# Attention output of all four chunks in one group, with the transposed probabilities kept in place

**Trace summary.** The page is one execution under the profiler, slowest core; times in us unless marked ns, Lnnn a source line. Parts: engine busy times, 40 slices in busy tenths (PEclk is TensorE's granted clock), DMA queues, the critical chain, the costliest instruction groups (busy, mean ns, idle before and its releaser), DMA issues.

```text
span 1543.2 us, 35448 instructions
## 1 busy us (share of the span) xinstructions
PE 1534.4 (99%) x13220; PEld 1347.3 (87%) x13220; DVE 1079.5 (70%) x2187; ACT 901.5 (58%) x3147; POOL 120.9 (8%) x103
## 2 busy tenths in 40 slices
PE   9999999999999999999999999999999999999998
PEld 5898888998888988889988889888898888898887
DVE  5777677676776776766767767677667677676765
ACT  4565565565555655655656656556555565565566
POOL 0000000000000000000000000000000000000000
PEclk9999999999999999999999999999999999999999
DMA  6100010000000000000000000001000010001000
GB/s 216 44 21 22 27 34 34 20 20 27 34 34 25 18 32 27 34 34 20 20 27 34 34 20 20 34 27 34 34 20 20 27 34 34 20 20 34 28 16 28
DMA packets 40389, 49.84 MB, mean 32 GB/s; under 512 B 3888, under 2 KB 20272, under 8 KB 40368
## 3 DMA queue, kind: packets, MB, share of 16 engines
q1 hardware_dynamic: 38640, 49.29, 9.2%
q10 hardware_dynamic: 1728, 0.27, 0.1%
HBM read 32.77 MB, written 16.78 MB: 32 GB/s over the span
## 4 chain that ended last, share of the span: by engine, by line
PE 97%; ACT 1%; DVE 1%; DMA 1%; SPq 0%; issue 0%; DVEq 0%
PE banks L731 12%; PE banks L732 12%; PE banks L733 12%; PE banks L720 11%; PE banks L721 11%; PE banks L719 11%; PE banks L881 8%; PE banks L853 5%; PE banks L892 4%; PE banks L784 4%; PE banks L799 4%; PE banks L743 4%; DMA xs<-in_L_gnn_weight 1%; ACT probs L387 0%; DVE w_lo L609 0%
## 5 line engine op out<-in xcount | busy, mean ns | idle before, releaser
L387 ACT ACTIVATE probs<-probs,nmax 128x128 f32<-128x128 f32 x1024 | 396.6, 394 | 3.2 <-DVE nmax L576 3.1
L570 DVE SCALAR_TENSOR_TENSOR probs<-banks,mask_add 128x512 f32<-128x512 f32 x256 | 170.3, 686 | 106.7 <-PE banks L881 55.9
L387 ACT ACTIVATION_READ_ACCUMULATOR probs<-probs,nmax 128x1 f32 x1024 | 197.1, 193 | 0.0
L396 ACT ACTIVATE probsT<-banks 128x512 f32<-128x512 f32 x256 | 145.0, 595 | 80.6 <-PE banks L881 78.8
L584 DVE TENSOR_TENSOR probs<-probs,rsums 128x512 f32<-128x512 f32 x256 | 179.4, 701 | 8.7
L576 DVE TENSOR_REDUCE nmax<-probs 128x4 f32<-128x512 f32 x256 | 171.0, 679 | 0.0
L378 ACT ACTIVATE qT<-banks,bq 128x256 f32<-128x256 f32 x128 | 60.7, 475 | 172.5 <-PE banks L733 172.5
L293 POOL TENSOR_TENSOR rstd<-var_eps,minus_half 128x2 f32<-128x2 f32 x64 | 44.6, 696 | 1374.6 <-DVE var_eps L494 1374.6
L881 PE MATMUL banks<-ident,probs 128*128 128x128 f32 x1024 | 151.8, 276 | 0.3 <-DVE probs L584 0.3
L731 PE MATMUL banks<-hT_hi,wq_hi 128*128 128x256 f32 x512 | 149.7, 292 | 0.0
L731 PE MATMUL banks<-hT_hi,m_hi 128*128 128x256 f32 x512 | 147.2, 288 | 1.0 <-DVE m_lo L614 1.0
(11 more groups left out here) (97 smaller groups left out, 3773.6 us busy)
## 6 DMA issues: line engine op xcount, KB each, us to landing
x_in_sb<-in_x SPq DMA_DIRECT2D x32, 512.0 KB, 3.2
out_x<-xs SPq DMA_DIRECT2D x31, 512.0 KB, 2.8
adj_sb<-in_adj SPq DMA_DIRECT2D x32, 128.0 KB, 2.1
adjT_sb<-in_adjT SPq DMA_DIRECT2D x32, 128.0 KB, 2.3
probs<-in_L_gnn_wq SPq DMA_DIRECT2D x4, 256.0 KB, 5.5
probsT<-in_L_gnn_wk SPq DMA_DIRECT2D x4, 256.0 KB, 5.7
xs<-in_L_gnn_weight SPq DMA_DIRECT2D x1, 1024.0 KB, 9.0
probs<-in_L_gnn_Wk SPq DMA_DIRECT2D x1, 1024.0 KB, 5.3
```

The costliest lines, as they stand in the source:

```text
L387: last = nc.scalar.activation(probs[:, s, j], probs[:, s, j], ACT.Exp, bias=nmax[:, s, j:j + 1], accum_out=sums[:, s, j:j + 1])
L396: nc.scalar.activation(probsT[:, u % SLOTS].rearrange("p h q -> p (h q)"), banks[:, tr_bank[u]], ACT.Copy).then_inc(probsT_ready, 1)
L570: nc.vector.scalar_tensor_tensor(probs[:, s], banks[:, 0:HC, i * P:(i + 1) * P], SCALE, mask_b, ALU.mult, ALU.add).then_inc(score_masked, 1)
```

**Starting point.**

| what | before |
|---|---|
| time, median of 3 | 1547.61 us |
| time of the profiled execution | 1545.11 us |
| its span | 1543.2 us |
| TensorE matmul busy | 1534.4 us (99%) |
| VectorE busy | 1079.5 us (70%) |
| ScalarE busy | 901.5 us (58%) |
| TensorE in the chain of waits | 97% |
| TensorE clock, in all 40 slices | 9 tenths or more of full speed |

**Reference program.**

```python
h = relu(layernorm(x));  x = x + graph_layer(h, adj, weight, wq, wk)
h = relu(layernorm(x))
q, k, v = heads(h @ Wq + bq), heads(h @ Wk + bk), heads(h @ Wv + bv)
scores = where(mask == 0, -inf, q @ k^T / sqrt(32))
x = x + (softmax(scores) @ v) @ Wo + bo
```

**Change tried.**

`probs` and its row statistics get eight slots, one for each unit, and `probsT` goes: the transposed probabilities are copied from PSUM back over the probabilities they came from. `probs_v` of half 0 moves, for all pairs but the last, from mid-pair to the next step, directly ahead of half 1; the two halves' attention splits (`att_hi` on ScalarE, `att_lo` on VectorE) move with it. The masking of a unit now waits for the `probs_v` that last read its slot instead of the transposes of the unit four before. The weights staged at the start use the two halves of `probs`.

```diff
-        probs = sb("probs", [P, SLOTS, HC, P])
+        probs = sb("probs", [P, UNITS, HC, P])
...
-        probsT = sb("probsT", [P, SLOTS, HC, P])
...
             def copy_probsT(g, u):
-                if u == SLOTS:
-
-                    wait(act, pv_done, g, 2, 1)
+
                 wait(act, tr_done, g, UNITS, u + 1)
-                nc.scalar.activation(probsT[:, u % SLOTS].rearrange("p h q -> p (h q)"), banks[:, tr_bank[u]],
+                nc.scalar.activation(probs[:, u].rearrange("p h q -> p (h q)"), banks[:, tr_bank[u]],
                                      ACT.Copy).then_inc(probsT_ready, 1)
...
                 if prev:
+                    att_hi(g - 1, 0)
                     att_hi(g - 1, 1)
                 exp_scores(g, 0)
...
                 if more:
-                    att_hi(g, 0)
                     place_qk(n, 2)
...
-                wait(dve, tr_done, g, UNITS, u + 1 - SLOTS)
+                wait(dve, pv_done, g, 2, u // SLOTS - 1)
...
                 if prev:
+                    att_lo(g - 1, 0)
                     att_lo(g - 1, 1)
                 if more:
                     masks(n, 1 - parity)
...
-                att_lo(g, 0)
+                if not more:
+                    att_lo(g, 0)
...
                 scores(g, 0, more)
                 if prev:
+                    probs_v(g - 1, 0)
                     probs_v(g - 1, 1)
...
                 transpose_probs(g, 4, more)
-                probs_v(g, 0)
+                if not more:
+                    probs_v(g, 0)
                 transpose_probs(g, 5, more)
```

More of the change, by code:

```diff
@@ L90, in graph_layers_kernel @@
         kT = sb("kT", [P, C, PAIR, P])
-        probs = sb("probs", [P, SLOTS, HC, P])
-        nmax = sb("nmax", [P, SLOTS, HC])
-        sums = sb("sums", [P, SLOTS, HC])
-        rsums = sb("rsums", [P, SLOTS, HC])
-        probsT = sb("probsT", [P, SLOTS, HC, P])
+        probs = sb("probs", [P, UNITS, HC, P])
+        nmax = sb("nmax", [P, UNITS, HC])
+        sums = sb("sums", [P, UNITS, HC])
+        rsums = sb("rsums", [P, UNITS, HC])
         attT_hi = sb("attT_hi", [P, C, PAIR, P], F32R)
@@ L191, in wait @@
                 eng.wait_ge(semaphore, value)
-        wq0T_sb = probs[:].rearrange("p s h k -> p s (h k)")
-        wk0T_sb = probsT[:].rearrange("p s h k -> p s (h k)")
+        wq0T_sb = probs[:, 0:SLOTS].rearrange("p s h k -> p s (h k)")
+        wk0T_sb = probs[:, SLOTS:UNITS].rearrange("p s h k -> p s (h k)")
         stage = [wq0T_sb, wk0T_sb, xs[:].rearrange("p a b d -> p (a b) d")]
@@ L383, in exp_scores @@
             def exp_scores(g, u):
-                s = u % SLOTS
                 wait(act, max_ready, g, UNITS, u + 1)
                 for j in range(HC):
-                    last = nc.scalar.activation(probs[:, s, j], probs[:, s, j], ACT.Exp,
-                                                bias=nmax[:, s, j:j + 1], accum_out=sums[:, s, j:j + 1])
+                    last = nc.scalar.activation(probs[:, u, j], probs[:, u, j], ACT.Exp,
+                                                bias=nmax[:, u, j:j + 1], accum_out=sums[:, u, j:j + 1])
                 last.then_inc(exp_ready, 1)
             def copy_probsT(g, u):
-                if u == SLOTS:
-                    wait(act, pv_done, g, 2, 1)
                 wait(act, tr_done, g, UNITS, u + 1)
-                nc.scalar.activation(probsT[:, u % SLOTS].rearrange("p h q -> p (h q)"), banks[:, tr_bank[u]],
+                nc.scalar.activation(probs[:, u].rearrange("p h q -> p (h q)"), banks[:, tr_bank[u]],
                                      ACT.Copy).then_inc(probsT_ready, 1)
@@ L563, in mask_scores @@
             def mask_scores(g, parity, u):
-                s, i = u % SLOTS, u % SLOTS
+                i = u % SLOTS
                 b = u % PAIR
                 wait(dve, score_done, g, 2, u // SLOTS + 1)
-                wait(dve, tr_done, g, UNITS, u + 1 - SLOTS)
+                wait(dve, pv_done, g, 2, u // SLOTS - 1)
                 mask_b = mask_add[:, parity, b:b + 1].to_broadcast([P, HC, P])
-                nc.vector.scalar_tensor_tensor(probs[:, s], banks[:, 0:HC, i * P:(i + 1) * P],
+                nc.vector.scalar_tensor_tensor(probs[:, u], banks[:, 0:HC, i * P:(i + 1) * P],
                                                SCALE, mask_b, ALU.mult, ALU.add).then_inc(score_masked, 1)
             def row_max(g, u):
-                s = u % SLOTS
                 wait(dve, score_masked, g, UNITS, u + 1)
-                nc.vector.tensor_reduce(nmax[:, s], probs[:, s], AXIS.X, ALU.max,
+                nc.vector.tensor_reduce(nmax[:, u], probs[:, u], AXIS.X, ALU.max,
                                         negate=True).then_inc(max_ready, 1)
             def normalise(g, u):
-                s = u % SLOTS
                 wait(dve, exp_ready, g, UNITS, u + 1)
-                nc.vector.reciprocal(rsums[:, s], sums[:, s]).then_inc(rsum_ready, 1)
+                nc.vector.reciprocal(rsums[:, u], sums[:, u]).then_inc(rsum_ready, 1)
                 wait(dve, rsum_ready, g, UNITS, u + 1)
-                nc.vector.tensor_tensor(probs[:, s], probs[:, s],
-                                        rsums[:, s].rearrange("p (h a) -> p h a", a=1).to_broadcast([P, HC, P]),
+                nc.vector.tensor_tensor(probs[:, u], probs[:, u],
+                                        rsums[:, u].rearrange("p (h a) -> p h a", a=1).to_broadcast([P, HC, P]),
                                         ALU.mult).then_inc(probs_ready, 1)
@@ L880, in transpose_probs @@
                 for j in range(HC):
-                    last = nc.tensor.transpose(banks[:, tr_bank[u], chunk(j)], probs[:, u % SLOTS, j], ident[:])
+                    last = nc.tensor.transpose(banks[:, tr_bank[u], chunk(j)], probs[:, u, j], ident[:])
                 last.then_inc(tr_done, 1)
@@ L893, in probs_v @@
                                                     v[:, b, head * DH:(head + 1) * DH],
-                                                    probsT[:, i * PAIR + b, j], start=True, stop=True)
+                                                    probs[:, half * SLOTS + i * PAIR + b, j], start=True, stop=True)
                 last.then_inc(pv_done, 1)
@@ L915, in last_probs_v @@
                                                 v[:, b, head * DH:(head + 1) * DH],
-                                                probsT[:, (c * PAIR + b) % SLOTS, j], start=True, stop=True)
+                                                probs[:, c * PAIR + b, j], start=True, stop=True)
                 last.then_inc(pv_done, 1)
```

**After the run.** Slower: a run takes 0.69% more time than it did.

The changed kernel takes 1559.24 us (median of 4 runs, 1557.96 to 1559.57) against 1547.9 us before (median of 4; a run of 1548.2 us has joined the three above): ratio 1.0069, 95% interval 1.0057 to 1.0082. It is 11.3 us slower, and lies 0.7 us above the top of the predicted range.

What follows compares the result with a forecast made beforehand. TensorE was taken to bound the kernel: per pair 0.83 us added against about 0.6 gained, net 0.2 to 0.3 us, 6 to 9 us in 30 pairs. Predicted 1554.5 us, range 1549 to 1558.5.

Steps and rivals of the forecast that it cites:

- the removed group: Mid-pair on TensorE: taking out the first half's probabilities-times-V group was to remove 1.11 us per pair.
- the gain left after the wait: Last transposes of the pair: TensorE waits there for VectorE's normalised probabilities, so only about 0.6 us of 1.11 is gained.
- The added group: Start of the next pair: 32 matmuls in front of the second half's group add 0.83 us, paid in full.
- the entry and exit of one group: Start of the next pair: both halves' matmuls share one group, which saves 0.28 us; alone about 9 us over 31 pairs.
- the other way that the prediction named: Last transposes: VectorE's chain moves up, no wait, 0.28 to 0.37 us per pair saved, about 1538 us; faster given 0.17.
- the new layout: Eight slots and in-place copies: no cost stated; freed waits on old transposes help VectorE only where it then waits for TensorE.
- The net cost: Whole pair on TensorE: 0.2 to 0.3 us more per pair, 6 to 9 us in 30 pairs.
- The four more attention operations at the head of a pair: VectorE and ScalarE, about 0.9 us each engine: nothing expected, as transposes and output projection have 2 to 3 us of slack.
- multiplied the loop's cost by 30: Whole kernel: 0.2 to 0.3 us per pair counted as 6 to 9 us in 30 pairs, with no separate end term.

**Why the time rose, and where the prediction went wrong.**

The main cause is that the move took 1.03 us of TensorE's work out of a stretch with only about 0.6 us of slack (the time that a result lies ready before TensorE uses it), and put 0.88 us into a stretch with none. The work is a group of 32 matmuls, the transposed probabilities of two chunks times V. Before the change, the last normalised probabilities of a pair were ready at 844.51 us, and TensorE began to load them at 845.13: 0.62 us. With the group gone, TensorE reached that point 1.03 us sooner and waited for VectorE 0.40 us; with the slower start of the last transposes this costs 0.45 us of each pair. VectorE could not be earlier because one of its two norm operations (they normalise the input of a later pair) stood 2.6 us while GpSimd added the output bias. With the bias addition cut to one of 512 columns (most of the bias left out) the changed kernel took 1542.76 us instead of 1559.24, and the kernel before, cut alike, 1548.02 against 1547.9. With nothing left out and only the last normalising put ahead of the norm operations, the changed kernel took 1547.44 us.

The SBUF — State Buffer page of the Trainium skill says under "Who interferes with whom" that VectorE and GpSimd share a pair of memory ports, and that of two instructions that need it the one that issues first holds it to its end while the other blocks. The traces agree: GpSimd's addition began 0.07 us ahead of the norm operation and took 2.40 us, and the norm operation's 0.55 us became 2.6; a normalising's 0.69 became 2.89.

Point by point:

- What the removed group costs in mid-pair was put at 1.11 us, and the gain left after the wait at about 0.6. Measured: 1.03 removed, 0.45 given back, 0.58 left. Right.
- The added group was put at 0.83 us; it took 0.88. Right. The difference of the two, the entry and exit of one group, was put at 0.28 us; measured it is 1.03 - 0.88 = 0.15, about half. In the forecast it hardly mattered, since the slack set the gain. But the other way that the prediction named, no wait and 0.28 to 0.37 us saved per pair, ending at about 1538 us, was priced too high by it, and no row led to the 0.37: with the wait taken away the pair took 47.09 us against 47.28, and the kernel 1542.76. These 0.19 us are about 0.15 from the joined group and 0.11 from faster query and key projections, less 0.08 for the new layout. The page TensorEngine Tiling (Array Packing) of the Trainium skill says under "Key Properties" that a change of tiling mode drains TensorE; the saving of 0.15 us agrees with that, but no run here shows that a drain is what it consists of.
- The net cost was put at 0.2 to 0.3 us per pair, 6 to 9 us. The whole pair grew by 0.29 us. By distances between starts the move makes 0.30 of it; the output projections add 0.06, and the query and key projections, 11.65 us per pair instead of 11.72, give 0.07 back, for a reason that no run shows. The prediction had neither, so it is in part luck that the pair came out at the forecast. Counted by runs, the move costs 47.57 - 47.36 = 0.21 us per pair on top of the new layout, 6.3 us in 30 pairs.
- The four more attention operations at the head of a pair were put at nothing. In the loop that was right: there no stretch but the output projections grew.
- The prediction gave the new layout no price. This step failed: with the layout alone the kernel took 1551.02 us. It moved the attention tiles by 192 bytes in each partition, and the output projection's matmuls ran 0.08 us per pair slower without any wait; with these tiles at their old distance the time was 1547.68 us. That is 2.4 us of the 11.3, or 1.9 by the changed kernel's own trace, where these matmuls ran 0.06 us slower.
- The prediction multiplied the loop's cost by 30 and took the end of the kernel as unchanged. This step failed too: with the last pair but one handled as before, the kernel took 1557.24 us, 2.0 less, and its end was 1.5 us shorter (66.72 against 68.25). In that pair the bias addition meets a normalising; the waits behind it, 0.66 us, and slower starts ate the whole gain of the removed group (2.51 us with it or without it), while the 0.88 us were paid. And the four more attention operations, free in the loop, delay the output projection there by 0.35 us, because no projections for a next pair cover them.

The move in the loop (6.3), the layout (2.4) and the end (1.7) make 10.4 of 11.3 us; the rest lies in the start and the first pair and wasn't told apart from its scatter. Without the layout and the end the time would by this sum have been about 1555 us, inside the predicted range.

**What to carry to other kernels.**

Before work is moved off the busiest engine in one stretch, take from the trace how long the other engines' results lie ready before it uses them there: only that much can be gained, while the place that receives the work pays in full. A wait that appears can be bought back by moving one operation on the waiting side into idle time, here 11.8 us by one line, which brought this kernel back to its old time and no further. Whether it would end below that with the tiles at their old distance as well was not tried. Price the last iterations by themselves, and when a layout changes, look at the distance between starts of matmuls that only read a moved tile.

**What the runs showed of the hardware.**

- The address of a matmul's operand can matter: with the two attention tiles 192 bytes further on in each partition, twelve matmuls that read them took 2.81 us instead of 2.75, and 2.75 when they were put back, with nothing waiting. Which of the two tiles it is, and why, was not tried; other distances than this one were not either.
- One GpSimd addition of 128x1024 (2.40 us) held up one VectorE operation for nearly its whole length, and which one depended on when GpSimd's program reached it: a norm operation in the loop (0.55 us became 2.6), a normalising in the last pair but one (0.69 became 2.89).
